# A block of conditioned attention and MLP on one core: attention product in two streams, and a reordered opening

## What was changed

Two things are changed. First, the values of v are laid out with HI and LO side by side as 128 columns of one stationary operand, so that one product with the HI probabilities and one with the LO probabilities give HI rows (0 to 63) and LO rows (64 to 127) of the output; the product LO by LO is then contained as well. ScalarE rounds the upper rows as before; VectorE takes the rest in two steps (upper rows less the rounded part, then plus the lower rows) through two tiles of `soft`. `out_proj` first multiplies the rounded part and then, behind its own wait, the rest. Second, in the opening and the first period the weight splits are put in another order and partly on other engines, `x_rest(1)` goes from VectorE to GpSimd, the semaphore for the first weights is raised in two steps, and one memset is gone.

```diff
--- before.py
+++ after.py
@@ -92,7 +92,7 @@
         kdiag_at = c1_at - 2 * HC * GT * 4
         kdiag = nc.alloc_sbuf_tensor_at("kdiag", [P, 2, HC, GT], F32R, offset=kdiag_at)
         x1_last = nc.alloc_sbuf_tensor_at("x1_last", [P, NQ, DIM], F32, offset=kdiag_at)
-        vdiag = sb("vdiag", [P, (2 * GB + 1) * 4 * HD], F32R)
+        vdiag = sb("vdiag", [P, GB, 2, 4 * HD], F32R)
         kv_hl = sb("kv_hl", [P, 2, GT], F32R)
         probsT = sb("probsT", [P, 2, GB, HC, SEQ], F32R)
         xphase = sb("xphase", [P, 2, GB, P + 2], F32R)
@@ -135,9 +135,9 @@
 
             return q_x[:, s, :].rearrange("p (b c s) -> p b c s", b=GB, c=PH)[:, :, 2 * k:2 * k + 2, :]
 
-        def av_part(half, q):
-
-            return avbank[q][0:64].rearrange("p a (b h s) -> p h s (a b)", b=2, h=HC)[:, 4 * half:4 * half + 4]
+        def av_part(half, q, s=HI):
+
+            return avbank[q][64 * s:64 * s + 64].rearrange("p a (b h s) -> p h s (a b)", b=2, h=HC)[:, 4 * half:4 * half + 4]
 
         def is_last(b):
             return isinstance(b, int) and b == GROUPS - 1
@@ -187,6 +187,10 @@
         def o_part(b, s, half, q):
 
             return o_of(b)[64 * half:64 * half + 64, s, :, q * P:(q + 1) * P].rearrange("p h (s b) -> p h s b", b=4)
+
+        def o_left(half, q):
+
+            return soft[64 * half:64 * half + 64, 4 + q, :].rearrange("p (h s b) -> p h s b", h=PH, b=4)
 
         def c1_part(s, q):
 
@@ -249,7 +253,7 @@
         s_mm, s_bias, s_max, s_sub, s_exp, s_sum, s_rec, s_norm, s_tr, p_hi, p_lo01, p_lo23 = (
             sem("s_mm"), sem("s_bias"), sem("s_max"), sem("s_sub"), sem("s_exp"), sem("s_sum"),
             sem("s_rec"), sem("s_norm"), sem("s_tr"), sem("p_hi"), sem("p_lo01"), sem("p_lo23"))
-        av_mm, o_hi, o_lo = sem("av_mm"), sem("o_hi"), sem("o_lo")
+        av_mm, o_hi, o_part_lo, o_lo = sem("av_mm"), sem("o_hi"), sem("o_part_lo"), sem("o_lo")
         wo_mm, x1_add = sem("wo_mm"), sem("x1_add")
         xph_hi, xph_lo = sem("xph_hi"), sem("xph_lo")
         y_mm, y_t, y_tr = sem("y_mm"), [sem(f"y_t{q}") for q in range(NQ)], sem("y_tr")
@@ -346,7 +350,7 @@
             sp.wait_ge(x_lo, NQ)
             load_first_x(2)
             load_by_block("worg")
-            sp.wait_ge(zeroed, 3)
+            sp.wait_ge(zeroed, 2)
             sp.wait_ge(kv_hi, 1)
             sp.wait_ge(kv_lo, 1)
             for h in range(0, HC, 2):
@@ -475,7 +479,6 @@
 
             def kv(g):
                 if isinstance(g, int) and g == 0:
-                    pe.wait_ge(kvc_hi, 1)
                     pe.wait_ge(kvc_lo, 1)
                 else:
                     pe.wait_ge(q_lo, 2 * g)
@@ -523,20 +526,25 @@
                 pe.wait_ge(p_lo01 if q == 0 else p_lo23, 2 * (b + 1))
                 for m in range(4):
                     n = 4 * q + m
-                    vs = [vdiag[:, (s * GB + n) * 4 * HD:(s * GB + n + 2) * 4 * HD] for s in (HI, LO)]
-                    ps = [probsT[:, s, n].rearrange("p a b -> p (a b)") for s in (HI, LO)]
-                    mm = split_mm(avbank[q][:, m // 2, m % 2 * GT:(m % 2 + 1) * GT],
-                                  vs[HI], vs[LO], ps[HI], ps[LO], True, True)
+                    v_both = vdiag[:, n].rearrange("p s n -> p (s n)")
+                    for s in (HI, LO):
+                        mm = pe.matmul(avbank[q][:, m // 2, m % 2 * GT:(m % 2 + 1) * GT], v_both,
+                                       probsT[:, s, n].rearrange("p a b -> p (a b)"), start=s == HI, stop=s == LO)
                 mm.then_inc(av_mm, 1)
 
             def out_proj(b, q):
 
                 pe.wait_ge(o_hi, 2 * (NQ * b + q + 1))
+                if is_last(b):
+                    pe.wait_ge(o_lo, 2 * (NQ * b + q + 1))
+                for c in range(PH):
+                    for s in (HI, LO):
+                        pe.matmul(attn_row(b, q), o_of(b)[:, HI, c, q * P:(q + 1) * P], W["wo"][:, s, c, :],
+                                  start=c == 0 and s == HI, stop=False)
                 pe.wait_ge(o_lo, 2 * (NQ * b + q + 1))
                 for c in range(PH):
-                    os = [o_of(b)[:, s, c, q * P:(q + 1) * P] for s in (HI, LO)]
-                    mm = split_mm(attn_row(b, q), os[HI], os[LO], W["wo"][:, HI, c, :], W["wo"][:, LO, c, :],
-                                  c == 0, c == PH - 1)
+                    mm = pe.matmul(attn_row(b, q), o_of(b)[:, LO, c, q * P:(q + 1) * P], W["wo"][:, HI, c, :],
+                                   start=False, stop=c == PH - 1)
                 mm.then_inc(wo_mm, 1)
 
             def conv(b, q):
@@ -599,7 +607,7 @@
             queries(0, 2)
             queries(0, 3)
             mix(1)
-            pe.wait_ge(zeroed, 3)
+            pe.wait_ge(zeroed, 2)
             pe.wait_ge(agg_done, 1)
             pe.wait_ge(ctx_done, 1)
             scores(0, 0)
@@ -630,6 +638,7 @@
             queries(2, 1)
             mix(3)
             queries(2, 2)
+            pe.wait_ge(kvc_lo, 2)
             conv(0, 0)
             pe.wait_ge(q_lo, 5)
             conv(0, 1)
@@ -861,39 +870,40 @@
             act.wait_ge(kvc_in, 16)
             act.activation(kv_in[:, :, 0:HD], kv_in[:, :, 0:HD], ACT.Copy, scale=HD ** -0.5).then_inc(kv_scaled, 1)
             act.wait_ge(kv_scaled, 1)
-            copy(wkv[:, HI], kv_in.unsqueeze(2).to_broadcast((P, PH, 4, 2 * HD)))
-            copy(wconv[:, HI].rearrange("p a b -> p (a b)"), kvc[:, 128:512]).then_inc(kvc_hi, 1)
-            for c in range(PH):
+            copy(wkv[:, HI], kv_in.unsqueeze(2).to_broadcast((P, PH, 4, 2 * HD))).then_inc(kvc_hi, 1)
+            for c in range(PH - 1):
                 split_weight("wq", c)
             act.wait_ge(agg_done, 1)
             c1_bias(0, 0)
             c1_bias(0, 1)
             c1_split(0, 0)
             c1_split(0, 1)
+            split_weight("wq", PH - 1)
+            copy(wconv[:, HI].rearrange("p a b -> p (a b)"), kvc[:, 128:512]).then_inc(kvc_hi, 1)
             x_split(1)
+            kv_split(0)
             x_split(2)
-            kv_split(0)
-            act.wait_ge(zeroed, 3)
+            split_weight("wo", 0)
+            split_weight("wo", 1)
+            act.wait_ge(zeroed, 2)
             act.wait_ge(kv_lo, 1)
             for h in range(1, HC, 2):
                 spread_first_k(h)
+            split_weight("wo", 2)
             q_split(0, 0)
             q_split(0, 1)
             act.wait_ge(v_ready, 1)
             c1_bias(1, 0)
             c1_bias(1, 1)
-            split_weight("wo", 0)
             c1_split(1, 0)
             c1_split(1, 1)
             exp(0, 0)
-            split_weight("wo", 1)
+            split_weight("wo", 3)
             exp(0, 1)
             act.wait_ge(v_tr, 1)
             act.wait_ge(k_spread, 16 * HC)
             kv_split(1)
-            split_weight("wo", 2)
             exp(0, 2)
-            split_weight("wo", 3)
             exp(0, 3)
             probs_split(0, 0)
             act.wait_ge(s_mm, PAIRS)
@@ -1053,7 +1063,6 @@
 
 
             pool.memset(kdiag[:].bitcast(F32).rearrange("p a b c -> p (a b c)"), 0.0).then_inc(zeroed, 1)
-            pool.memset(vdiag[:].bitcast(F32), 0.0).then_inc(zeroed, 1)
             pool.memset(xphase[:, :, :, 0:P + 2:P + 1].bitcast(F32), 0.0).then_inc(zeroed, 1)
 
             def split_weight(name, c):
@@ -1085,17 +1094,18 @@
                     ALU.mult).then_inc(mix_ready, 1)
 
             def v_spread(g):
-                pool.wait_ge(zeroed, 3)
+                pool.wait_ge(zeroed, 2)
 
                 pool.wait_ge(v_tr, g + 1)
                 if not (isinstance(g, int) and g == 0):
                     pool.wait_ge(av_mm, NQ * g)
-                pool.tensor_tensor(
-                    vdiag[:, 0:2 * GB * 4 * HD].rearrange("p (n c d) -> p n c d", c=4, d=HD),
-                    vnat.rearrange("p (n e) -> p n e", e=2 * HD)[:, :, HD:2 * HD].unsqueeze(2)
-                    .to_broadcast((P, 2 * GB, 4, HD)),
-                    kp("quad").unsqueeze(1).unsqueeze(3).to_broadcast((P, 2 * GB, 4, HD)),
-                    ALU.mult).then_inc(v_ready, 1)
+                for s in (HI, LO):
+                    last = pool.tensor_tensor(
+                        vdiag[:, :, s, :].rearrange("p b (c d) -> p b c d", c=4),
+                        vnat.rearrange("p (s b e) -> p s b e", s=2, b=GB)[:, s, :, HD:2 * HD].unsqueeze(2)
+                        .to_broadcast((P, GB, 4, HD)),
+                        kp("quad").unsqueeze(1).unsqueeze(3).to_broadcast((P, GB, 4, HD)), ALU.mult)
+                last.then_inc(v_ready, 1)
 
             def heads(ap):
                 return ap.rearrange("p (h k) -> p h k", k=SEQ)
@@ -1117,15 +1127,17 @@
                 pool.tensor_tensor(s, s, srec[:, p, :].unsqueeze(2).to_broadcast((P, 2 * HC, SEQ)),
                                    ALU.mult).then_inc(s_norm, 1)
 
+            pool.wait_ge(x_lo, 1)
+            x_split(0, 1)
             pool.wait_ge(kvc_hi, 1)
             pool.wait_ge(mix_ready, 1)
```

(39 more changed lines are left out.)

## What the kernel has to compute

```python
# x: (64, 32, 512) float32; 32 heads of 16; one shared k and one shared v head
h    = gelu(gelu(cond @ W0 + b0) @ W1 + b1)
att  = softmax(h @ W2 + b2)                       # 8 kernels mixed per batch element
c1   = einsum("boi,bih->boh", att @ weight, x) + (att @ bias_k)[:, :, None]
q    = (c1 @ Wq).reshape(b, 32, 32, 16);  k, v = split(c1 @ Wkv)
s    = q . k / 4 + alibi, causal over the 32 rows
x    = x + (softmax(s) @ v) @ Wo
y    = grouped_conv(x, 9 taps, 4 groups) + context + fside
c    = softmax(((mean(y) @ Wq2.T) @ keys.T) / sqrt(128))       # 8 experts of rank 64
out  = x + y @ W_org.T + sum_e c_e * (y @ down_e) @ up_e
```

## Where the time went without the edit

| | before |
|---|---|
| median of three runs | 376.1 us |
| profiled execution | 375.4 us |
| its span | 373.5 us |
| TensorE busy | 350.3 us, 94% |
| VectorE busy | 283.4 us, 76% |
| ScalarE busy | 158.2 us, 42% |
| GpSimd busy | 159.4 us, 43% |
| granted TensorE clock | 1.00 throughout |

### Profiler output for the unedited kernel

The page is one execution under the profiler, slowest core; times in us unless marked ns, Lnnn a source line. Parts: engine busy times, 40 slices in busy tenths (PEclk is TensorE's granted clock), DMA queues, the critical chain, the costliest instruction groups (busy, mean ns, idle before and its releaser), DMA issues.

```text
span 373.5 us, 6130 instructions
## 1 busy us (share of the span) xinstructions
PE 350.3 (94%) x2152; PEld 308.9 (83%) x2152; DVE 283.4 (76%) x503; ACT 158.2 (42%) x309; POOL 159.4 (43%) x140
## 2 busy tenths in 40 slices
PE   3899888798999999999999999999998998999996
PEld 2689777687898988989898988989897886889895
DVE  2959999988568965988579965988469889864642
ACT  4735765452326412562326413562226325442300
POOL 5496576893438205760348305650227139000000
PEclk9999999999999999999999999999999999999999
DMA  8859102300332113310341113400343010431011
GB/s 279 298 121 303 42 0 86 113 2 0 112 95 84 23 56 86 138 28 0 112 126 44 26 51 93 109 0 1 113 106 92 2 56 26 145 84 30 0 58 56
DMA packets 23219, 29.88 MB, mean 80 GB/s; under 512 B 2464, under 2 KB 12832, under 8 KB 23200
## 3 DMA queue, kind: packets, MB, share of 16 engines
q1 hardware_dynamic: 22448, 28.18, 25.2%
q10 hardware_dynamic: 752, 1.45, 1.1%
HBM read 19.13 MB, written 8.39 MB: 74 GB/s over the span
## 4 chain that ended last, share of the span: by engine, by line
PE 64%; DVE 4%; POOL 4%; DMA 2%; ACT 1%; issue 1%; POOLq 0%; DVEq 0%
PE rows L413 9%; PE rows L414 8%; PE rows L415 8%; PE feat L413 7%; PE feat L414 7%; PE feat L415 7%; PE score L413 4%; PE score L414 4%; PE score L415 4%; PE aux L413 2%; PE aux L414 2%; PE aux L415 2%; POOL soft L1117 2%; POOL soft L1106 1%; DMA swap<-x 1%; DVE smx L1334 1%
## 5 line engine op out<-in xcount | busy, mean ns | idle before, releaser
L1106 POOL TENSOR_TENSOR soft<-soft,smx 128x512 f32<-128x512 f32 x32 | 33.9, 1064 | 53.0 <-DVE smx L1334 52.9
L1093 POOL TENSOR_TENSOR vdiag<-tmp,keep 128x1024 fp32r<-128x1024 f32 x8 | 16.2, 2029 | 77.8 <-PE aux L415 77.7
L812 ACT ACTIVATE soft<-soft 128x512 f32<-128x512 f32 x32 | 20.1, 630 | 54.2 <-POOL soft L1106 54.1
L1117 POOL TENSOR_TENSOR soft<-soft,srec 128x512 f32<-128x512 f32 x32 | 36.5, 1142 | 9.8 <-DVE srec L1341 9.4
L413 PE MATMUL feat<-y,wd 128*128 128x256 f32 x128 | 36.8, 288 | 0.0
L414 PE MATMUL feat<-c,wq 128*128 128x256 f32 x128 | 36.2, 283 | 0.0
L414 PE MATMUL feat<-y,wd 128*128 128x256 f32 x128 | 36.2, 282 | 0.0
L415 PE MATMUL feat<-c,wq 128*128 128x256 f32 x128 | 36.2, 282 | 0.0
L415 PE MATMUL feat<-y,wd 128*128 128x256 f32 x128 | 36.1, 282 | 0.0
L413 PE MATMUL feat<-c,wq 128*128 128x256 f32 x128 | 36.1, 282 | 0.0
L766 ACT ACTIVATE probsT<-soft 128x512 fp32r<-128x512 f32 x32 | 20.4, 638 | 20.2 <-DVE soft L1352 20.1
(11 more groups left out here) (235 smaller groups left out, 1101.3 us busy)
## 6 DMA issues: line engine op xcount, KB each, us to landing
xin<-swap SPq DMA_DIRECT2D x16, 256.0 KB, 2.7
staging<-in_x SPq DMA_DIRECT2D x6, 512.0 KB, 3.9
x<-in_x SPq DMA_DIRECT2D x12, 256.0 KB, 2.8
swap<-x SPq DMA_DIRECT2D x12, 256.0 KB, 2.7
out<-x SPq DMA_DIRECT2D x12, 256.0 KB, 2.0
kdiag<-kv_hl SPq DMA_DIRECT2D x60, 32.0 KB, 2.0
wq_raw<-in_wq SPq DMA_DIRECT2D x2, 512.0 KB, 8.0
wo_raw<-in_wo SPq DMA_DIRECT2D x2, 512.0 KB, 10.4
```

The lines of the kernel that those rows point to most:

```text
L812: act.activation(soft[:, p, :], soft[:, p, :], ACT.Exp).then_inc(s_exp, 1)
L1093: pool.tensor_tensor(vdiag[:, 0:2 * GB * 4 * HD].rearrange("p (n c d) -> p n c d", c=4, d=HD), vnat.rearrange("p (n e) -> p n e", e=2 * HD ...
L1106: pool.tensor_tensor(s, s, smx[:, p, :].unsqueeze(2).to_broadcast((P, 2 * HC, SEQ)), ALU.subtract).then_inc(s_sub, 1)
L1117: pool.tensor_tensor(s, s, srec[:, p, :].unsqueeze(2).to_broadcast((P, 2 * HC, SEQ)), ALU.mult).then_inc(s_norm, 1)
```

## Forecast, written ahead of the run

The prediction took TensorE to bound the steady stretch and VectorE the first period. It summed 4.8 us (steady) + 2.0 (opening) - 1.5 (end) = 5.3 us off 376.1, giving 370.8 us, range 367.5 to 374.0.

## Timing with the edit

Change in run time: +1.8%.

The changed kernel takes 382.5 us, median of four runs (382.1 to 384.9), against 376.1 us before: the ratio is 1.0183, with a 95% interval of 1.0162 to 1.0204. It is slower, where 370.8 us was forecast.

What follows compares the result with a forecast made beforehand.

Steps and rivals of the forecast that it cites:

- TensorE is the bound in the steady periods, and two streams take 0.96 us off it in each: Between 200 and 240 us TensorE is always busy; eight fewer matmuls per group, 0.12 us apart, save 0.96 us per group.
- the share of 85% for VectorE: In a steady period of some 35 us, VectorE was estimated to be busy for 85% of the time.
- I keep the 4.8 us whole: Five steady groups save 4.8 us; the projection's eight opening products, 1.8 us, should hide the longer rest.
- Two us gained in the opening: In the opening VectorE sheds 3.2 us net; TensorE recovers about 2, the first product's saving included.
- A net loss of 1.5 us at the end: Between 310 and 325 us, the last two groups add 5.6 us to nearly full VectorE, against 1.9 us saved.
- The strongest way to the other side, 378 us: Longer rest delays each period's projection by over 1 us, the saving becomes waits, the end loses 3 us; slower: 0.07.

## Afterwards

### Why the prediction was wrong

The main cause of the slowdown is the second step of the output rest. (The output rest is the attention output less its rounded part, taken by VectorE; the second step adds the lower rows, which hold the product with the rest of v.) It is four more VectorE operations of 0.7 us per group, and in the last two groups they lie in the chain on which everything waits. From the first addition to the output rows of the fifth group to that of the last, the changed kernel takes 112.9 us and the kernel before 106.2. With the second step left out in the last two groups alone, the whole kernel took 377.5 us instead of 382.5; with the old three-matmul product in those two groups, 376.8 us.

The sum had three terms: 4.8 us gained in the steady periods, 2.0 gained in the opening, 1.5 lost at the end. The traces show 0.1 gained in four steady periods, no clear gain in the opening, and 6.6 us lost at the end.

- **TensorE is the bound in the steady periods, and two streams take 0.96 us off it in each: right.** The eight matmuls are gone, 0.12 us each. With the second step of the rest left out everywhere, a period fell from 42.3 to 41.1 us and the kernel took 368.7 us. (The period is 42 us, and not the 35 that the prediction had; the share of 85% for VectorE was right, 33.58 of 40.00 us.)
- **"I keep the 4.8 us whole", as the first eight products of the output projection hide the longer rest: the first step that failed.** Four steady periods took 169.1 us, and 169.2 before. The rest of the first half ends at 185.98 us (184.56 + 1.42) and the last four products start at 186.03; the 24 matmuls of the projection took 5.96 us from start to start, 5.53 before and 5.47 with the one-step rest. So 0.43 us of this period go there. All of VectorE behind it comes later too: counted from its first addition to the output rows, its first addition to the residual starts at 9.7 us (189.22 - 179.48), where it was 8.7 (187.07 - 178.41). In three of the four periods TensorE then waits 0.43 to 0.50 us for the rest of y, where it did not wait at all. Together that is up to 0.93 us of the 0.96 saved. A busy share of 85% says nothing about a stretch in which VectorE has 5.7 us of work in one piece, with TensorE waiting for its end.
- **Two us gained in the opening: failed as a term of this sum.** The reordering alone, with the old product, measured 1.2 us less. With the longer rest as well, the first output addition came at 93.3 to 94.4 us in five kernels with this opening, 93.5 before: no gain shows that is clear of this scatter. The 2.44 and 3.54 us of weight rests did leave VectorE's full stretch. But the three put in its early gap took 3.63 us there, 1.21 each, where two took 1.28 us together (from 14.36 us) beside an idle GpSimd. From 24 to 28 us GpSimd was busy for 3.84 of the 4 us, and for 4.00 of 4.00 before the change. The Trainium skill, SBUF — State Buffer, section Who interferes with whom, says that a VectorE instruction with two inputs in SBUF contends with a GpSimd instruction that reads SBUF; these rests are of that kind, and the trace agrees (1.21 against 0.64 us). They ended after the gap did, and the first query rest slid from 26.58 to 27.78 us. The larger delay came by another way. In the new order GpSimd waits 4.96 us for ScalarE to round the convolution weights, its product for mixing the kernels of group 2 starts at 28.74 instead of 24.52 us, and VectorE waits 1.14 us for that. The first score bias slid from 29.13 to 32.64 us; it stands at 32.63 with the reordering alone too, where the three weight rests took 4.52 us, so it hangs on GpSimd and not on them. The first attention product slid from 43.44 to 46.94 us, most of which the later periods of the opening made up again.
- **A net loss of 1.5 us at the end: the right side, and mis-sized.** It measured 6.6 us. TensorE's saved 1.9 us against VectorE's added 5.6 would have been 3.7, and the prediction gave no reason for taking 1.5. VectorE's order puts both rests of group 6 ahead of the last sum of group 7's softmax, which moved from 4.2 to 7.3 us behind the first rest. Before, the result of that sum lay ready 0.9 us before GpSimd took it up (314.56 and 315.49 us); the added 2.8 us used that up, and GpSimd, the last probabilities and TensorE now wait for VectorE. The convolution of group 6 waits for both rests of group 7, which end at 332.40 us where they ended at 325.03, and it moved from 325.2 to 332.5 us. 5.5 us of the loss go with the last two groups. Another 1.2 us arise just ahead of them, behind group 5's longer rests, where the convolutions wait 0.78 and 1.20 us (0.21 before).
- **The clock: not foreseen.** TensorE's gap before group 7 grew from 1.16 to 2.48 us, and the clock granted behind it was 0.63 and 0.52 for 4 us, so for most of them the lower level, 1.2 GHz. Eight attention matmuls took 1.67 us from start to start at it, 0.95 at 2.4 GHz. The Trainium skill, TensorE: Matmul & The Clock Gate, section What's actually happening, has it that "the default state is throttled, and activity releases the throttle"; the trace agrees, with 1.00 before the gap and 0.52 behind it. The low clock is no main part of the loss: with the gap filled by three matmuls the kernel took 381.4 us, 1.1 us less by the times and 1.6 by the ratios, and two of its executions with a mean clock of 1.000 took no less than the others. Nor is it VectorE's doing alone: with the second step left out in the last two groups TensorE still had a gap there, of 2.98 us, as the two streams leave it less to do, and the clock behind it was 0.50; with the old product in those groups the gap was 1.15 us and the clock behind it stayed at 1.00 (each in the profiled execution).
- **The strongest way to the other side, 378 us, named the mechanism** (the longer rest turns the saving into waits and 3 us are lost at the end), but I gave any slowdown 7 in 100. The rows already held what should have raised that: between 315 and 320 us VectorE was free for 0.91 of 5.00 us, and it was to take 2.8 us more for each of two groups within 15 us.

What stays open: where in the opening the reordering alone gains its 1.2 us, as single executions scatter there by 1.1 us, and how the 1.2 us ahead of the last two groups are made up.

### What to carry to other kernels

Work moved from a full engine to a half-idle one is paid where the full engine waits for that work: lay the added operations into the timeline of each stage, the last groups first, and look at what stands behind them in the engine's fixed order. Look also at whose input the moved work delays: here GpSimd's wait of 4.96 us for weights rounded later. Operations put in a gap cost what they cost beside their neighbours there, 1.21 us each in place of 0.64. Here the two streams were worth 1.2 us a period without the second VectorE step, and nothing with it.

### What the runs showed of the hardware

- A product with full 32-bit operands and 512 columns takes 0.82 us of TensorE (eleven in 9.04 us; the trace has two records for each), and one with the rounded format 0.23 us: three of the rounded kind, as in this kernel, are cheaper (0.69 us) than one full.
- In the last groups the lower clock came behind gaps of TensorE that the kernel before did not have: behind 2.48 us (changed kernel), 2.98 (second step left out in the last two groups), 3.01 (left out everywhere), and, once the first gap was filled, behind one of 1.77 us. Six matmuls of 512 columns that fell into it took 2.48 us (one-step rest in the last two groups) and 2.29 us (changed kernel) from start to start, 1.38 at full clock.
- VectorE's operations on 64 partitions with 512 columns take 0.69 us, as long as those on 128 partitions with 512 columns (0.69): the second step costs as much for half the rows.
